# A vision tower with routed experts: the threshold search on slices of 16 partitions, feed-forward loops written out, table indices read in place, short last expert steps

**Trace summary.** How to read it: one execution, slowest core, us unless ns; L and a number is a source line. 1 busy time by engine, 2 the same in 40 slices (tenths; PEclk the granted TensorE clock), 3 DMA queues, 4 the chain that set the end, 5 groups by cost and what they waited for, 6 DMA issues and landing times. The chain is left out here.

```text
span 3769.8 us, 91854 instructions
## 1 busy us (share of the span) xinstructions
PE 3253.7 (86%) x34982; PEld 2529.3 (67%) x34982; DVE 2706.7 (72%) x6150; ACT 1503.5 (40%) x2989; POOL 1643.3 (44%) x2049
## 2 busy tenths in 40 slices
PE   6999998599999999999966114996699999998986
PEld 6888887488888888887842102775367767765765
DVE  5888886588888888888847786552366666666876
ACT  3444443166666666666643101321233333332221
POOL 2555555266666666666630101677100000005776
PEclk9999999599999999999989556998799999998998
DMA  4666665556565656665636101444333333226775
GB/s 142 193 193 190 189 188 156 141 133 171 141 175 142 168 145 165 152 158 147 162 108 194 30 0 50 129 124 119 96 108 103 108 106 105 96 82 162 196 196 146
DMA packets 450399, 519.29 MB, mean 138 GB/s; under 512 B 63917, under 2 KB 419979, under 8 KB 449572
## 3 DMA queue, kind: packets, MB, share of 16 engines
q1 hardware_dynamic: 428552, 474.63, 44.5%
q0 software_dynamic: 21504, 39.94, 4.0%
HBM read 308.37 MB, written 215.94 MB: 139 GB/s over the span
## 5 line engine op out<-in xcount | busy, mean ns | idle before, releaser
L848 DVE TENSOR_REDUCE p_mx<-p_psS 98x2 f32<-98x390 f32 (+1 forms) x1024 | 526.2, 555 | 0.0
L797 ACT ACTIVATE p_probs<-p_psE 98x392 f32<-98x392 f32 x1024 | 449.1, 495 | 0.0
L794 ACT ACTIVATE p_after<-p_psF 98x392 f32<-98x392 f32 x512 | 254.9, 498 | 472.1 <-PE p_psF L940 463.9
L842 DVE COPY_PREDICATED p_psS<-p_later,p_psD 98x196 f32<-98x196 uint32 x1024 | 330.1, 361 | 110.2 <-PE p_psS L926 101.8
L743 POOL TENSOR_SCALAR_AFFINE_SELECT p_after<-p_after 98x392 f32<-98x392 f32 x512 | 273.7, 535 | 233.8 <-ACT p_after L794 233.5
L1285 POOL COPY sb_wt<-sb_gw 112x8 f32 (+1 forms) x28 | 7.4, 264 | 760.7 <-DMA sb_gw<-scratch_gw 760.6
L747 POOL TENSOR_SCALAR_AFFINE_SELECT p_probs<-p_probs 98x392 f32<-98x392 f32 x512 | 273.8, 535 | 85.5 <-ACT p_probs L797 80.0
L1291 POOL DMA_INDIRECT sb_ye<-scratch_ye,sb_idx x224 | 245.9, 1098 | 83.0 <-issue 59.1
L963 PE MATMUL p_psO<-p_probs,p_v 98*32 98x196 f32 x4096 | 279.4, 345 | 2.3 <-POOL p_probs L747 2.2
L1275 POOL DMA_INDIRECT scratch_xe<-sa_xs,sa_idx x224 | 221.0, 986 | 112.6 <-issue 76.4
L419 POOL TENSOR_TENSOR p_rt<-p_rt 128x784 f32<-128x784 f32 x64 | 187.1, 2923 | 122.7 <-DVE p_st L397 122.7
(11 more groups left out here) (287 smaller groups left out, 10398.6 us busy)
## 6 DMA issues: line engine op xcount, KB each, us to landing
scratch_stack<-p_st SPq DMA_DIRECT2D x64, 784.0 KB, 6.1
p_x<-in_x SPq DMA_DIRECT2D x32, 1176.0 KB, 9.5
p_L<-scratch_stack SPq DMA_DIRECT2D x192, 196.0 KB, 4.3
p_U<-scratch_stack SPq DMA_DIRECT2D x192, 196.0 KB, 4.4
scratch_xe<-p_zero SPq DMA_DIRECT2D x32, 1024.0 KB, 5.8
ex_xin<-scratch_xe SPq DMA_DIRECT2D x64, 512.0 KB, 4.0
scratch_ye<-ex_y SPq DMA_DIRECT2D x64, 512.0 KB, 2.8
scratch_h<-p_h SPq DMA_DIRECT2D x32, 392.0 KB
```

What stands on the lines that cost most here:

```text
L794: act.activation(after[c][:].rearrange("p h t -> p (h t)"), psF[:, 0:4 * TILE], ACT.Exp, scale=DK ** -0.5).then_inc(p_ok.sem, 1)
L797: act.activation(probs[c][:, b, :], psE[:, b, 0:PAIR], ACT.Exp, scale=DK ** -0.5).then_inc(p_ok.sem, 1)
L842: nc.vector.copy_predicated(own[:, :, c * TILE:(c + 1) * TILE], later[:].unsqueeze(1).broadcast_to([TILE, 2, TILE]), upper).then_inc(chose ...
L848: nc.vector.tensor_reduce(mx[g1][:, c, 4 * q1 + 2 * b:4 * q1 + 2 * b + 2], own, AX.X, ALU.max).then_inc(s_max.sem, 1)
```

**Old kernel.**

- runs, median (lowest to highest): 3774.37 us (3768.81 to 3776.14), 3 runs
- profiled execution, its own time: 3771.53 us
- span of its trace: 3769.8 us, 91854 instructions
- busy PE: 3253.7 us (86%), 34982 matmuls
- busy PE weight loads (beside PE): 2529.3 us (67%)
- busy DVE: 2706.7 us (72%)
- busy ACT: 1503.5 us (40%)
- busy POOL: 1643.3 us (44%)
- granted TensorE clock: 0.928 of full speed

**Computes.**

```
xf   = layernorm(h)                                    # 12544 x 256
s    = sigmoid(xf @ proj_w.T + proj_b) + expert_bias   # 8 experts
topk_w, topk_idx = top_k(softmax(log(clip(s))), 2);  topk_w /= topk_w.sum(-1)
cap  = 3920
wmat = where(assigned, pair_w, -inf)                   # expert x (token, choice)
kept_w, kept_pair = top_k(wmat, cap)                   # an expert keeps its 3920 largest weights
xe   = xf[pair_tok[kept_pair]]
oe   = gelu(xe @ fc1_w.T + fc1_b) @ fc2_w.T + fc2_b    # 256 -> 512 -> 256, per expert
y    = zeros.at[kept_tok].add(oe * kept_w)
sh   = gelu(xf @ sh1_w.T + sh1_b) @ sh2_w.T + sh2_b    # 256 -> 1024 -> 256, every token
out  = h + sh + y
```

**Change tried.**

- **Attend.** After the zeros are made, SP issues eight more writes of zeros, one per expert, over the 176 rows of `ye` beyond the 3920th, ahead of the walk.
- **Route.** The weights are also laid out by slices of 16 tiles (`by_slice`), transposed with seven transposes into `wT` with a partition for every expert and tile of a slice (128 partitions x 784), and the search runs there, each partition with its expert's threshold. Compare and count are one instruction (`hits`, `count_of`); a matmul with the block matrix `same` sums the counts of the 16 partitions of an expert. The 30 turns are written out. The thresholds are found in two halves of 15 bits, brought back to 112 partitions with two matmuls. ACT copies `wT` before it starts on the networks' weights.
- **Feed forward.** All steps are written out. POOL's transfers take row numbers straight from the table, and DVE its weights from `gw`. The eighth step of an expert takes 336 rows as three tiles of 112.

```diff
@@ attend, SP
                 sp.wait_ge(zeroed, 1)
+                rest = (ROOM - CAP) // 2
+                for x in range(EXPERTS):
+                    sp.dma_start(d["ye"][x * ROOM + CAP:(x + 1) * ROOM, :].rearrange("(p r) c -> p r c", r=2),
+                                 zero[0:rest].unsqueeze(1).broadcast_to([rest, 2, C])).then_inc(spare, 16)
@@ feed_forward
-            last = -(-4 // body)
-            with eng.Fori(1, steps // body - last) as j:
-                for r in range(body):
-                    position(j, r)
-            for i in range(steps // body - last, steps // body):
+            for i in range(1, steps // body):
                 for r in range(body):
                     position(i, r)
+        def cut_of(n):
+            if experts > 1 and n % per_expert == per_expert - 1:
+                left = CAP - (per_expert - 1) * N
+                return left // 3, 3, left
+            return tile, tiles, N
...
-                    if known(n, 1, steps):
-                        pool.wait_ge(sent.sems[v], sent.at(b - 2, v))
-                    nc.gpsimd.tensor_copy(idx[v][:], table[:, bass.ds(b * BLOCK, BLOCK), :]).then_inc(idx_ok.sem, 1)
-                    pool.wait_ge(idx_ok.sem, idx_ok.at(n, v + 1))
                     pool.wait_ge(xs_in.sems[v], xs_in.at(b, v))
                     for t in range(BLOCK):
                         for k in range(2):
                             nc.gpsimd.indirect_dma_start(
-                                out=d["xe"], out_offset=bass.IndirectOffsetOnAxis(ap=idx[v][:, t, k:k + 1], axis=0),
+                                out=d["xe"], out_offset=bass.IndirectOffsetOnAxis(ap=table[:, b * BLOCK + t, k:k + 1], axis=0),
...
                     pool.wait_ge(done[v].sem, done[v].at(n - 2))
-                    nc.gpsimd.tensor_copy(wt[v][u][:], gw[:, at, :]).then_inc(wt_ok[v].sem, 1)
-                    nc.gpsimd.tensor_copy(idx[v][u][:], table[:, at, :]).then_inc(idx_ok[v].sem, 1)
-                    pool.wait_ge(idx_ok[v].sem, idx_ok[v].at(n))
...
@@ three_products' operands, ACT's and DVE's, in every step of an expert
-                            three_products(nc, psG[m % ahead][:, 0:N], [
-                                (w1h[w][:, c, rows], w1l[w][:, c, rows], xh[v][:, c, :], xl[v][:, c, :]) for c in range(2)])
+                            three_products(nc, psG[m % ahead][:, 0:cols], [
+                                (w1h[w][:, c, rows], w1l[w][:, c, rows], xh[v][:, c, 0:cols], xl[v][:, c, 0:cols]) for c in range(2)])
@@ route, ACT
                 act.activation(c[:], z[:], ACT.Sigmoid).then_inc(sig_ok, 1)
+                act.wait_ge(wT_in_psum, 1)
+                for half in range(2):
+                    these = slice(4 * GROUP * half, min(4 * GROUP * (half + 1), strips * GROUP))
+                    act.activation(wT[:, these], psT[:, half, 0:these.stop - these.start], ACT.Copy).then_inc(wT_ok, 1)
                 act.wait_ge(w_in, 16 * 4 * len(networks))
@@ route, DVE
+                tt(by_slice[:].rearrange("p j e g -> p g j e"), w[:].rearrange("p (g j) e -> p g j e", j=strips),
+                   t1[:].rearrange("p (g j) e -> p g j e", j=strips), ALU.add).then_inc(strips_ok, 1)
                 tt(w[:], w[:], t1[:], ALU.add).then_inc(chain, 1)
...
+                for b in reversed(range(BITS)):
                     dve.wait_ge(chain, links())
+                    ts(hits[:], wT[:], cut[:].bitcast(F32), 0.0, ALU.is_ge, ALU.add, accum_out=count_of[:]).then_inc(summed, 1)
+                    if b:
+                        tt(ahead[:], own[:], bits[:, b - 1:b], ALU.bitwise_or).then_inc(chain, 1)
+                    dve.wait_ge(counted, BITS - b)
+                    ts(take[:], psK[:, 0:1], float(CAP), float(1 << b), ALU.is_ge, ALU.mult).then_inc(chain, 1)
                     dve.wait_ge(chain, links())
+                    if b:
+                        tt(cut[:], ahead[:], take[:], ALU.bitwise_or).then_inc(chain, 1)
+                    tt(own[:], own[:], take[:], ALU.bitwise_or).then_inc(chain, 1)
@@ route, PE
-                with pe.Fori(0, BITS) as b:
-                    pe.wait_ge(search.sem, search.at(b, 2))
-                    pe.wait_ge(search.sem, search.at(b - 1, 5))
-                    nc.tensor.matmul(psC[:], ones32[:], part[:], start=True, stop=True).then_inc(counted.sem, 1)
+                pe.wait_ge(strips_ok, 1)
+                for j in range(strips):
+                    last = nc.tensor.transpose(psT[:, j // 4, j % 4 * GROUP:(j % 4 + 1) * GROUP],
+                                               by_slice[:, j].rearrange("p e g -> p (e g)"), ident[0:GROUP, 0:GROUP])
+                last.then_inc(wT_in_psum, 1)
+                for n in range(BITS):
+                    pe.wait_ge(summed, n + 1)
+                    nc.tensor.matmul(psK[:, 0:1], same[:].rearrange("p e g -> p (e g)"), count_of[:], start=True, stop=True).then_inc(counted, 1)
```

More of the change, by code:

```diff
@@ L1088, in feed_forward @@
             xs = [sb(f"xs{v}", [tile, BLOCK, C]) for v in range(2)]
-            idx = [sb(f"idx{v}", [tile, BLOCK, 2], U32) for v in range(2)]
         if collect:
@@ L1118, in feed_forward @@
             ye_in = [Transfers(nc, ctx, name + f"ye{v}_in", 8, pool=True) for v in range(2)]
-            idx_ok, wt_ok = [signal(f"idx{v}") for v in range(2)], [signal(f"weights{v}") for v in range(2)]
             sums, done = [signal(f"sums{v}", 2) for v in range(2)], [signal(f"total{v}") for v in range(2)]
@@ L1252, in _ @@
             def _(pool):
-                if send:
-                    idx_ok.open(pool)
-                if collect:
-                    for v in range(2):
-                        idx_ok[v].open(pool)
-                        wt_ok[v].open(pool)
                 if send or collect:
@@ L1446, in position @@
                         pe.wait_ge(split_ok.sem, split_ok.at(n))
+                        rows, count, _ = cut_of(n)
                         for b in range(banks):
@@ L1452, in position @@
                                 pe.wait_ge(yev_ok.sem, yev_ok.at(n - 1, max(j for j in range(banks) if j % 2 == b) + 1))
-                            for t in range(2 * b, min(2 * b + 2, tiles)):
-                                cut = slice(t * tile, (t + 1) * tile)
-                                last = three_products(nc, psY[b % 2][:, t % 2, :], [
+                            for t in range(2 * b, min(2 * b + 2, count)):
+                                cut = slice(t * rows, (t + 1) * rows)
+                                last = three_products(nc, psY[b % 2][0:rows, t % 2, :], [
                                     (gh[u][:, m, cut], gl[u][:, m, cut], w2h[w][:, m, :], w2l[w][:, m, :]) for m in range(chunks)])
@@ L1505, in route @@
         onesrow = sb("onesrow", [GROUP, TILES])
-        cur, cand, bit, take = (sb(x, [GROUP, EXPERTS], U32) for x in ("cur", "cand", "bit", "take"))
-        bitf, half = sb("bitf", [GROUP, 1]), sb("half", [GROUP, 1])
+        cur, low15 = (sb(x, [GROUP, EXPERTS], U32) for x in ("cur", "low15"))
         part, more = sb("part", [GROUP, EXPERTS]), sb("more", [GROUP, EXPERTS])
+        strips = TILES // SLICES
+        by_slice = sb("by_slice", [GROUP, strips, EXPERTS, SLICES])
+        wT, hits = (sb(x, [128, strips * GROUP]) for x in ("wT", "hits"))
+        own, cut, take, ahead = (sb(x, [128, 1], U32) for x in ("own", "cut", "take", "ahead"))
+        piece, halves = sb("piece", [128, 2], U32), sb("halves", [128, 2], U32)
+        bits = sb("bits", [128, BITS], U32)
+        count_of, piecef = sb("count_of", [128, 1]), sb("piecef", [128, 2])
+        blk8, same, pieces = sb("blk8", [128, EXPERTS]), sb("same", [128, EXPERTS, SLICES]), sb("pieces", [128, 2, EXPERTS])
+        ones128 = sb("ones128", [128, GROUP])
         sidx, gidx = sb("sidx", [GROUP, TILES, 2], U32), sb("gidx", [GROUP, TILES, 2], U32)
@@ L1616, in _ @@
             def _(dve):
-                for s in (stats_ok, mv_ok, rstd_ok, xf_ok, zw_ok, search):
+                for s in (stats_ok, mv_ok, rstd_ok, xf_ok, zw_ok):
                     s.open(dve)
@@ L1622, in _ @@
                 nc.vector.memset(onesrow[:], 1.0)
-                nc.vector.memset(cur[:], 0)
-                nc.vector.memset(bitf[:], 2.0 ** (BITS - 1)).then_inc(made, 1)
-                dve.wait_ge(setup, 16 * 7)
+                nc.vector.memset(ones128[:], 1.0)
+                nc.vector.memset(own[:], 0)
+                nc.vector.memset(halves[:, 0:1], (1 << BITS) - (1 << 15))
+                nc.vector.memset(halves[:, 1:2], (1 << 15) - 1)
+                for b in range(BITS):
+                    last = nc.vector.memset(bits[:, b:b + 1], 1 << b)
+                last.then_inc(made, 1)
+                dve.wait_ge(setup, 16 * 8)
+                nc.vector.tensor_copy(same[:], blk8[:].unsqueeze(2).broadcast_to([128, EXPERTS, SLICES])).then_inc(made, 1)
                 nc.vector.tensor_copy(tri[:], tri32[:]).then_inc(made, 1)
@@ new lines, in _ @@
```

(9 more changed lines are left out.)

106 lines of the change are left out of this document (54 added, 52 removed).

**Forecast.** The prediction took the kernel as a serial chain of stages, bound by PE at attend's start and in the experts, DVE in the search, POOL in "sa_" and "sb_". Terms summed to -137.7 from 3771.53 us, so 3634 us, range 3610 to 3663.

**Outcome.** Run time went down by 3.8%.

The changed kernel takes 3629.3 us (median of 4 runs, 3621.77 to 3636.08) against 3774.1 us: ratio 0.9619, 95% interval 0.960 to 0.964. 3634 was predicted, so the total is right to 5 us. The execution that was profiled is the slowest of the four: 3636.08 us, span 3634.4, which is 135.4 us shorter than the span of before. The prediction summed to -137.7 from the profiled execution of before; between the medians the difference is -144.8.

The account below looks back on a forecast made before the run.

Parts of the forecast that it names:

- "sa_" -23: Send stage before the experts: without copies, gaps of 0.30 us between all of POOL's sends, 23 us less.
- "ex_" -28.9: Experts' stage: eight short steps on PE save 27.0 us and the loop's edge 1.95 us.
- "sb_" -28.2: Gather stage behind the experts: gaps of 0.30 us between all of POOL's gathers, 28.2 us less.
- The search -66: Route's threshold search on DVE: 30 turns of 2.43 us, 79.4 us in all instead of 145.4.
- The split +0.7: POOL's four weight subtractions move from beside `top` to beside the search: 9.1 us back, 9.8 us lost.
- Compare and count at 1.05: One search instruction on 128 x 784: 1.05 us a turn, bounds 0.57 and 1.55.
- Attend +7: Attend's start: eight writes of zeros ahead of the loads for which PE waits, 7 us of delay.
- The second estimate, 9.2 us: Attend's zeros if 88 partitions use only 11 of 16 transfer engines: 9.2 us, 2.2 more than taken.
- the term of +0.7: Route's start: an eighth constant, 30 small fills and one copy, 0.7 us more, bounds 0 and 1.5.
- Code is not waited for: Against a rival: written-out code must be fetched, at 1.95 us a packet 94 us more, 3728 us; chance 0.02.
- transfers and PE did not take POOL's gain: Against a rival: "sa_" or "sb_" loses its gain, 3657 to 3662 us, without both 3685; chance 0.10.
- rival (c): Search or zeros worse: compare and count +15 us, or zeros at 9 or more, 3649 to 3653 us; chance 0.08.

Follow-up runs that it names:

- the copies kept: The changed kernel with POOL's copies of the row numbers and its waits put back in both stages beside the experts': 3675.1 us, ratio 0.9725.
- full steps: The changed kernel with 512 rows in every step of the experts: 3657.1 us, ratio 0.9686.
- the split ahead: The changed kernel with ACT's high parts of the weights made ahead of its copies of `wT`, as before the change: 3630.5 us, ratio 0.9607.
- those on 16 partitions: The changed kernel with each write of zeros laid out as 16 partitions of 11 rows, not 88 of 2: 3635.5 us, ratio 0.9621.
- The pair of kernels on one chip: The changed kernel with the send stage's row loads at the head of SP's step, 3611.7 us; the same with the zeros written later, 3601.8 us.
- search alone: The kernel before with the new search and nothing else of the change: 3702.6 us, ratio 0.9799.
- compare twice: The changed kernel with one more compare in each search turn, without the sum, into an unread buffer: 3649.2 us, ratio 0.9658.
- the rows' loads in the old place: Kernels whose send-stage row loads still stand behind SP's store; with these loads moved to the head of SP's step: 3611.7 us, ratio 0.9573.

**Why the prediction was right, step by step.**

- **"sa_" -23, "ex_" -28.9, "sb_" -28.2**: measured -23.1, -28.5, -27.9. The mechanism is right: each was a count of instructions times a row at the engine that had been shown to wait for nothing else. The runs with the copies kept (+46) and with full steps (+27.0 in the stage) show it. The half microsecond is in part luck. In "sb_" gathers 5.1 us shorter cancel 6.2 us more of waiting for DVE, and over the nine profiles with this code there the stretch takes 312.4 to 318.5 us. In "ex_" the edge's 1.95 us is gone, but the stage's first steps vary by 1.4 us; and eight steps at 3.40 us (11.29 less 7.89) make 27.2, not the 27.0 of the sum. PE's idle share in the two stages beside it was misread, too: by the earlier trace rows it is 16 and 19%, not 12 to 19; nothing in the sum hangs on it.
- **The search -66**: the stretch went from 145.4 to 79.6 us (2128.77 to 2208.37), of which 8.0 are the subtractions'; without them it is -73.8, 7.8 us better than the term. All of that is the turn, put at 2.43 us and measured at 2.17: about half of the difference because I had let `own` wait for `cut`, the rest in `take` and in the time of the count. What stands in front and behind took 4.3 and 2.3 us, as forecast.
- **The split +0.7**: measured -1.1 (+8.0 in the search, -9.1 in `top`). With the split ahead the slow steps moved back, as the theory says. The four subtractions were put at about 4 us each, 16 in all; they take 12.3 us beside the search's small steps (4.06, 4.05, 2.11 and 2.12) and took 14.9 beside `top`. That is why 9.8 was a little high.
- **Compare and count at 1.05**: 1.03. The 0.55 of the plain form, my lower bound, is real for the plain form only: the second compare without the sum adds 17.3 us in 30 turns, 0.58 us each.
- **Attend +7**: the term of the sum that was mis-sized; in this execution it is 11.0. The wait is 6.0 of it (5.1 on average: to the maxima's arrival seven profiles with the eight writes in front, those on 16 partitions left out, take 41.0 us, five without 35.9). What I did not count is that PE got its full clock later in this execution, which is the other 5.0; over all profiles with zeros in front the stretch behind it takes 1217.8 to 1227.7 us (mean 1222.9), without them 1217.2 to 1222.7 (mean 1219.5). The pair of kernels on one chip puts the whole price at 9.9 us. Nor did I count SP's 10.3 us of issuing, so that bytes over bandwidth gave nearly the right wait is not shown to be the reason for it. The second estimate, 9.2 us, scaled 227 GB/s by 11/16; the zeros alone moved at some 260 with 0.7 of the engines busy.
- **The total**: that it is right to 5 us is in part luck. The search with its split came 9.6 us better than its terms, attend, route's loop and "sa_"'s first step 11.2 us worse, and the two cancel.
- **What stays open**: the +3.7 of route's start and loop and the +3.1 of the first step of "sa_". The start itself, to the first row of statistics, took 7.43 us instead of 7.33, so the term of +0.7 is too large and the rest lies in the loop. Over 13 profiles start and loop took 146.3 to 154.2 us with no relation to any edit (search alone 154.2, compare twice 146.3). In the first step of "sa_" the granted clock was 0.82 and 0.83 in two windows of 10 us where it had been 0.95 and 1.00 before, so the clock rose at other moments; what sets them was not tried. Over the eleven profiles with the rows' loads in the old place this stretch took 57.5 to 61.3 us, again with no relation to any edit.
- **The rivals**: none came as a whole. Code is not waited for in a way that the time shows, and transfers and PE did not take POOL's gain, though PE's last matmul now ends 22 us before POOL's last send in "sa_", and DVE's hold on POOL rose to 6.8 us. Of rival (c) the zeros at 9 us or more did come, if the late clock is counted with them; the better search hid it in the total.

**What to carry to other kernels.**

Where stages run one after another, find each stage's one engine that waits for nothing, and count what the change takes off it; such sums were right to a few microseconds in the three feed-forward stages here, and they added up. A new transfer is priced by its place in the queue more than by its bytes: 1.44 MB in front of loads that PE waits for cost 5 to 6 us and in five of eight profiles a later clock. Spread over eight later pairs the same bytes cost nothing that the profile shows: attend behind the maxima took 1220.1 and 1219.4 us with them, 1217.2 to 1222.7 without. Count also how long the queue's own engine needs to issue the new transfers. When POOL issues transfers one by one, look at the gaps between groups: a copy of eight numbers in a partition and the wait for it cost nearly a microsecond each time.

**What the runs showed of the hardware.**

- Steps on one number in a partition took up to 4.01 us instead of 0.15 beside POOL's subtractions, and ended with them; `hits` (1.03 us), which goes through one table in SBUF, and `take` (0.15 us), which reads PSUM, were not held.
- A compare of 128 x 784 took 0.54 us of DVE's time, and 0.95 where it also summed.
- Zeros read from 16 partitions moved at some 90 GB/s with the transfer engines 0.8 to 0.9 busy, from 88 partitions at some 260 GB/s with 0.7.
- SP took 10.3 us to issue eight writes of 176 rows from 88 partitions while the transfers were busy, and 16.4 us from 16 partitions.
- From 20 to 40 us behind PE's wait for the maxima the granted clock was 0.65 to 0.69 on average after 8.8 to 9.6 us of waiting (five profiles), and 0.50 (five) or 0.62 to 0.66 (three) after 13.4 to 21.2 us. Attend took some 5 us longer where it was late.
